# Weight splits taken apart on GpSimd, and another order of work around and behind the last scores

## The diff under test

On GpSimd the split of a pair of experts' weights falls into `round_w12` and `rest_of_w12`. The rounding of pair 2 comes ahead of the first channel terms, the remainders of expert 4 ahead of the first gates and those of expert 5 behind them; `lo_done` counts experts instead of pairs. The values of the second half are copied by VectorE in place of ScalarE. `choose_tiles` of the row table comes one step sooner. Behind the last scores ScalarE, VectorE and TensorE take the `du`, ranking and places of pair 2 sooner, turn tile 0 later, and take the gates and places of pair 3 at other points of the first tiles.

```diff
--- before.py
+++ after.py
@@ -601,20 +601,28 @@
                                    bo_rows[:, :].rearrange("t (a d) -> t a d", a=1).to_broadcast([T, HALF, D]),
                                    ALU.add).then_inc(xbo_done, 1)
 
-            def split_w12(q):
+            def round_w12(q):
 
                 if q == 0:
                     pool.wait_ge(in_w12[0], 16)
                     pool.wait_ge(in_w12[1], 16)
-                pieces = [(e, i) for e in (2 * q, 2 * q + 1) for i in range(2)]
-                for e, i in pieces:
-                    last = pool.tensor_copy(w12_hi[:, e, HID * i:HID * i + HID], w12_nat[:, e, i, :])
+                for e in (2 * q, 2 * q + 1):
+                    for i in range(2):
+                        last = pool.tensor_copy(w12_hi[:, e, HID * i:HID * i + HID], w12_nat[:, e, i, :])
                 last.then_inc(hi_done, 1)
-                pool.wait_ge(hi_done, q + 1)
-                for e, i in pieces:
+
+            def rest_of_w12(e):
+
+                pool.wait_ge(hi_done, e // 2 + 1)
+                for i in range(2):
                     last = pool.tensor_tensor(w12_lo[:, e, HID * i:HID * i + HID], w12_nat[:, e, i, :],
                                               w12_hi[:, e, HID * i:HID * i + HID].bitcast(F32), ALU.subtract)
                 last.then_inc(lo_done, 1)
+
+            def split_w12(q):
+                round_w12(q)
+                rest_of_w12(2 * q)
+                rest_of_w12(2 * q + 1)
 
             def late_slots():
                 pool.wait_ge(k_low, 2)
@@ -678,11 +686,13 @@
             split_w12(0)
             late_slots()
             split_w12(1)
+            round_w12(2)
             channel_terms(0)
             add_output_bias(1)
             repeat_du(0)
+            rest_of_w12(4)
             carry_gates(0)
-            split_w12(2)
+            rest_of_w12(5)
             split_w12(3)
             channel_terms(1)
             pool.wait_ge(fill_out, 16)
@@ -755,14 +765,12 @@
                 act.wait_ge(du_done, u + 1)
                 nc.scalar.activation(pay[:, batches(u), 1, 0:D], pay[:, batches(u), 0, 0:D], ACT.Copy).then_inc(pay_du, 1)
 
-            def copy_v(half):
-                bank = ps_u[:, :] if half else ps_s[1][:, 0:512]
-                act.wait_ge(v_mm, half + 1)
+            def copy_v():
+                act.wait_ge(v_mm, 1)
                 act.wait_ge(c_zero, 1)
-                first = HALF * QC * half
                 nc.scalar.activation(
-                    v_pad[:, first:first + HALF * QC, :].rearrange("j n (r x) -> j n r x", x=32 + DH)[:, :, :, 0:DH],
-                    bank.rearrange("j (n r d) -> j n r d", r=QR, d=DH), ACT.Copy).then_inc(v_cp, 1)
+                    v_pad[:, 0:HALF * QC, :].rearrange("j n (r x) -> j n r x", x=32 + DH)[:, :, :, 0:DH],
+                    ps_s[1][:, 0:512].rearrange("j (n r d) -> j n r d", r=QR, d=DH), ACT.Copy).then_inc(v_cp, 1)
 
             def exps(n, first, end):
                 b, z = n // 2, n % 2
@@ -837,12 +845,10 @@
             act.wait_ge(c_slots, 1)
             copy_q(0)
             slots()
-            copy_v(0)
+            copy_v()
             for n in range(STEPS):
                 if n == 1:
                     copy_q(1)
-                if n == 6:
-                    copy_v(1)
                 if n % 4 == 0 and n >= 8:
                     copy_duT((n - 8) // 4)
                 if n % 4 == 1 and n >= 9:
@@ -862,29 +868,29 @@
                     copy_probsT_half(n - 2, 1)
                 exps(n, QC, 2 * QC)
             copy_probsT_half(STEPS - 2, 1)
+            copy_duT(2)
             copy_probsT_half(STEPS - 1, 0)
             spread_inverses(B - 1)
-            copy_duT(2)
             first_residual(3)
             copy_invT(4)
             repeat_du(2)
+            tanh_gap(2)
             round_x(0)
             first_residual(4)
-            tanh_gap(2)
             round_x(1)
             repeat_du(3)
+            tanh_tile(0)
             copy_duT(3)
-            tanh_tile(0)
             round_x(2)
             for t in range(1, TILES + 2):
+                if t == 2:
+                    tanh_gap(3)
                 if t < TILES and t != FIRST:
                     tanh_tile(t)
                 if t == 1:
                     repeat_du(4)
                 if t >= 2:
                     weigh_tile(t - 2)
-                if t == 2:
-                    tanh_gap(3)
                 if t - 1 < TILES:
                     copy_turned(t - 1)
                 if t == FIRST:
@@ -932,6 +938,13 @@
                 nc.vector.tensor_tensor(hT[:, part, :], bank.rearrange("d (b t) -> d b t", b=HALF),
                                         cond_bias[:, part].rearrange("d (b a) -> d b a", a=1)
                                         .to_broadcast([D, HALF, T]), ALU.add).then_inc(hT_cp, 1)
+
+            def late_values():
+
+                dve.wait_ge(v_mm, 2)
+                nc.vector.tensor_copy(
+                    v_pad[:, HALF * QC:2 * HALF * QC, :].rearrange("j n (r x) -> j n r x", x=32 + DH)[:, :, :, 0:DH],
+                    ps_u[:, :].rearrange("j (n r d) -> j n r d", r=QR, d=DH)).then_inc(v_cp, 1)
 
             def invert_sums(b):
                 dve.wait_ge(exp_done, 2 * b + 2)
@@ -1194,10 +1207,12 @@
                     diffuse((m - 8) // 4)
                 if m % 4 == 1 and m >= 9:
                     rank_experts((m - 9) // 4)
+                if m == 6:
+                    late_values()
                 if m == STEPS - 2:
                     rate_tiles()
+                    choose_tiles()
                 if m == STEPS - 1:
-                    choose_tiles()
                     tabulate_first()
                 row_max(m, 0)
                 if m % 4 == 2 and m >= 6:
@@ -1223,19 +1238,19 @@
                 if m >= 2 and not second_half_by_act(m - 2):
                     copy_probsT_half(m - 2, 1)
             diffuse_along(2)
+            diffuse(2)
             copy_probsT_half(STEPS - 2, 0)
-            diffuse(2)
             norm_y(3)
             invert_sums(B - 1)
             count_first()
+            what_first_leave()
             copy_probsT_half(STEPS - 1, 1)
-            what_first_leave()
+            rank_experts(2)
             norm_y(4)
-            rest_of_x(0)
-            rank_experts(2)
+            find_places(2)
             diffuse_along(3)
             diffuse(3)
-            find_places(2)
+            rest_of_x(0)
             diffuse_along(4)
             diffuse(4)
             rest_of_x(1)
@@ -1247,7 +1262,7 @@
                 if t == FIRST:
                     rest_of_x(SECOND)
                 silu(t)
-                if t == 2:
+                if t == 1:
                     find_places(3)
                 gate_hidden(t)
                 if t == 3:
@@ -1477,7 +1492,7 @@
                 if j == 0:
                     pe.wait_ge(x_hi, g + 1)
                 if t == 0:
-                    pe.wait_ge(lo_done, 4)
+                    pe.wait_ge(lo_done, E)
                     pe.wait_ge(exp_done, STEPS)
                 if t == 1:
 
@@ -1613,22 +1628,22 @@
             transpose_probs_half(STEPS - 2, 0)
             weigh_values(STEPS - 3)
             transpose_probs_half(STEPS - 2, 1)
+            transpose_du(2)
             start_residual(3)
             transpose_probs_half(STEPS - 1, 0)
             transpose_probs_half(STEPS - 1, 1)
-            transpose_du(2)
+            score_experts(2)
+            end_residual(3)
             weigh_values(STEPS - 2)
-            end_residual(3)
             transpose_inverses(4)
             weigh_values(STEPS - 1)
-            turn_x(0)
-            score_experts(2)
-            laplace_tokens(3)
+            positions(2)
             start_residual(4)
             end_residual(4)
+            laplace_tokens(3)
+            turn_x(0)
             turn_x(1)
             laplace_tokens(4)
-            positions(2)
             experts[0] = load_expert(0)
             expert_up(0, experts[0])
             experts[1] = load_expert(1)
@@ -1638,16 +1653,17 @@
                 if t < TILES:
                     if t == FIRST + E:
                         experts[t] = load_expert(t)
+                    if t == 2:
+                        expert_down(0, experts[0])
+                        positions(3)
                     if t != FIRST:
                         expert_up(t, experts[t])
                     if t + 1 < TILES and t + 1 != FIRST + E:
                         experts[t + 1] = load_expert(t + 1)
-                if t >= 2:
+                if t > 2:
                     expert_down(t - 2, experts[t - 2])
                 if t == 1:
                     score_experts(3)
-                if t == 2:
-                    positions(3)
                 if t - 1 < TILES:
                     turn_hidden(t - 1)
                 if t == 1:
```

## The computation

```python
def cond(x, cat, W, b):                       # a matrix chosen for each batch
    return einsum('bsd,bdh->bsh', x, W[cat]) + b[cat][:, None, :]

def attn(x, ...):                             # 16 heads of 8, folded to rank 32
    q, k, v = heads(x @ Wq.T + bq), heads(x @ Wk.T + bk), heads(x @ Wv.T + bv)
    scores = einsum('bhir,bhjr->bhij', q @ Wq_lsr, k @ Wk_lsr) * scale   # causal
    return merge(softmax(scores) @ v) @ Wo.T + bo

def cond2(y, zX, zY, zR):                     # du
    return zX * lap_x(y) + zY * lap_y(y) + zR * y * (1.0 - y)

def ffn(x, Wg, W1, W2, W3):                   # x is du here
    top_vals, top_idx = top_k(x @ Wg, 2)
    w = softmax(top_vals)
    return sum over the two e of  w_e * ((silu(x @ W1[e]) * (x @ W2[e])) @ W3[e])

x = x + attn(cond(x, cat, W, b), ...)
x = x + ffn(cond2(x, zX, zY, zR), Wg, W1, W2, W3)
```

## Where the time went without the edit

| | |
|---|---|
| median of 3 runs | 148.11 us (148.01 to 149.47) |
| the profiled execution | 147.57 us, span 145.8 us |
| PE / DVE / ACT / POOL busy | 125.2 / 96.3 / 90.9 / 94.3 us |
| mean granted TensorE clock | 0.921 of full speed |
| chain that ended last | PE 49%, POOL 17%, issue 12%, ACT 6%, DMA 5%, DVE 5% |

### One profiled run, no edit

The page is one execution under the profiler, slowest core; times in us unless marked ns, Lnnn a source line. Parts: engine busy times, 40 slices in busy tenths (PEclk is TensorE's granted clock), DMA queues, the critical chain, the costliest instruction groups (busy, mean ns, idle before and its releaser), DMA issues.

```text
span 145.8 us, 3590 instructions
## 1 busy us (share of the span) xinstructions
PE 125.2 (86%) x1023; PEld 85.5 (59%) x1023; DVE 96.3 (66%) x270; ACT 90.9 (62%) x384; POOL 94.3 (65%) x167
## 2 busy tenths in 40 slices
PE   5999998999999996599998988899789999996100
PEld 5987534656655662437466765576567878874000
DVE  4947669885998872955469776687556676684003
ACT  0323899998889996486287641576456777765100
POOL 6988869999650999753723076667785765666500
PEclk9999999999999999955569999999999999999755
DMA  3659996789995000110100221111554311331042
GB/s 81 189 120 306 183 290 202 278 274 278 342 327 159 2 4 0 37 37 4 55 21 18 57 63 35 55 35 42 131 145 102 112 55 39 94 112 41 0 144 74
DMA packets 13357, 16.57 MB, mean 114 GB/s; under 512 B 2196, under 2 KB 12056, under 8 KB 13241
## 3 DMA queue, kind: packets, MB, share of 16 engines
q1 hardware_dynamic: 10009, 13.27, 31.1%
q0 software_dynamic: 1632, 2.24, 6.2%
q10 hardware_dynamic: 1696, 0.82, 1.9%
HBM read 13.31 MB, written 9.59 MB: 157 GB/s over the span
## 4 chain that ended last, share of the span: by engine, by line
PE 49%; POOL 17%; issue 12%; ACT 6%; DMA 5%; DVE 5%; SPq 3%; POOLq 0%; DVEq 0%
POOL y_lines L668 10%; PE ps_s L1332 9%; PE ps_t L1348 9%; PE ps_m L1366 5%; PE ps_u L1520 4%; POOL w_lo L615 4%; ACT probs L776 4%; PE ps_s L1328 3%; SPq L465 3%; DMA w_nat<-y_lines 2%; POOL w_hi L611 2%; DMA x_tiles<-sorted_du 2%; DMA y_lines<-xT,x_tiles 1%; PE ps_s L1459 1%; PE ps_s L1278 1%
## 5 line engine op out<-in xcount | busy, mean ns | idle before, releaser
L776 ACT ACTIVATE probs<-ps_s,neg_max 128x128 f32<-128x128 f32 x128 | 45.8, 420 | 6.7 <-DVE neg_max L903 6.6
L776 ACT ACTIVATION_READ_ACCUMULATOR probs<-ps_s,neg_max 128x1 f32 x128 | 32.4, 260 | 0.0
L668 POOL DMA_INDIRECT y_lines<-w_nat,x_tiles x24 | 23.8, 992 | 11.9 <-issue 8.3
L903 DVE TENSOR_REDUCE neg_max<-ps_s 128x4 f32<-128x512 f32 x32 | 20.8, 684 | 9.2 <-PE ps_s L1332 8.9
L661 POOL DMA_INDIRECT sorted_du<-pay,place_i x16 | 15.7, 982 | 8.6 <-DVE place_i L1007 3.9
L1348 PE MATMUL ps_t<-ident,probs 128*128 128x128 f32 x128 | 19.5, 297 | 0.5 <-DVE probsT L911 0.4
L1332 PE MATMUL ps_s<-k_slot,qT 32*128 32x512 f32 x64 | 19.9, 702 | 0.0
L1514 PE MATMUL ps_t<-w_sb,hiddenT 128*128 (+1 forms) x100 | 16.9, 292 | 2.2 <-ACT hiddenT L821 1.8
L1514 PEld LDWEIGHTS ps_t<-w_sb,hiddenT 128*128 128x128 f32 x100 | 13.5, 190 | 8.7 <-issue 6.5
L1348 PEld LDWEIGHTS ps_t<-ident,probs 128*128 128x128 f32 x128 | 15.3, 151 | 4.0 <-issue 3.8
L911 DVE COPY probsT<-ps_t 128x512 f32<-128x512 f32 x26 | 16.7, 667 | 1.3 <-PE ps_t L1348 1.2
(11 more groups left out here) (269 smaller groups left out, 249.2 us busy)
## 6 DMA issues: line engine op xcount, KB each, us to landing
sorted_du<-blank_rows SPq DMA_DIRECT2D x1, 5850.0 KB, 22.3
w_nat<-in_L_ffn_W_dram SPq DMA_DIRECT2D x2, 1024.0 KB, 8.9
x_tiles<-sorted_du SPq DMA_DIRECT2D x25, 65.0 KB, 1.9
w_nat<-y_lines SPq DMA_DIRECT2D x3, 256.0 KB, 3.0
x_nat<-in_x_dram SPq DMA_DIRECT2D x2, 256.0 KB, 3.5
cond_w_sb<-in_L_cond_W_dram SPq DMA_DIRECT2D x6, 64.0 KB, 2.5
y_lines<-w_nat,x_tiles POOLq DMA_INDIRECT x24
out_dram<-x_nat SPq DMA_DIRECT2D x3, 128.0 KB, 1.9
```

The source lines that it names most:

```text
L668: pool.indirect_dma_start(out=y_lines, out_offset=bass.IndirectOffsetOnAxis(ap=x_tile(t)[:, D:D + 1].bitcast(I32), axis=0), in_=y_tile(t), ...
L776: last = nc.scalar.activation(probs[:, n % 3, i, :], ps_s[z][:, T * i:T * i + T], ACT.Exp, bias=neg_max[:, z, i:i + 1], accum_out=row_sum[ ...
L903: nc.vector.tensor_reduce(neg_max[:, n % 2, QC * i:QC * i + QC], s_bank(n, i).rearrange("i (c j) -> i c j", c=QC), AX, ALU.max, negate=True)\
```

## A guess before measuring

TensorE was taken to set the pace through the scores: 2.8 us of hole plus 6.3 us of low clock make 9.1 us, with 0.5 us from the order behind the scores 9.6 us, giving 138.5 us, range 136.5 to 143.5.

## On the chip

The kernel now needs 5.2% less time.

The changed kernel took 141.0 us (median; 140.45 to 144.27) against 148.79 us for the kernel before in the same comparison: a ratio of 0.9481, interval 0.94 to 0.9562. The profiled execution took 141.49 us with a span of 139.8 us (145.8 before) and a mean granted clock of 0.947 (0.921 before). Executions more than 1.5% above the fastest of the same kernel are left out of the ratios, but not out of the medians.

A forecast was written before the change was run, and what follows sets the result against it.

The forecast's parts named there:

- The main cause: Scores, step 12: GpSimd's channel terms of pair 1 come 2.8 us sooner, closing TensorE's hole of about that size.
- the size of the hole: TensorE in step 12 of the scores: some 2.8 us without work in the 4.00 us from 56 on.
- The low clock's share: Two steps from 61.60 to 75.05 us: 6.3 us too many at 3.6 us a step, saved if the clock stays up.
- 0.5 us more from the order behind the scores: Behind the last scores: pair 2 ranked and pair 3's places found sooner, both scatters start earlier, estimated 0.5 us.

## Looking back

### Why the prediction was right, and where it missed

The forecast was 138.5 us with a range of 136.5 to 143.5; the kernel took 141.0 us (ratio to before 0.9481, interval 0.94 to 0.9562).

**The main cause, as forecast.** Before the change GpSimd split two pairs of expert weights ahead of the channel terms of batch pair 1, and TensorE stood still for 2.8 us in step 12 of the attention (busy 1.22 us of the 4.00 from 56 on), then worked at a granted clock of 0.50 (1.2 GHz) from about 61 until near 75 us. Moving 2.8 us of the splits into GpSimd's waits removes both. With that move alone the kernel took 141.02 us (ratio 0.9471); with everything but that move it took 149.2 us against 147.23 us before (ratio 1.0178). The channel terms ended 2.6 us sooner, and the size of the hole was right: five steps shrank from 20.74 to 17.98 us, 2.8 us.

**The hole and its clock are two costs.** With the hole filled by 22 transposes of the identity and nothing else changed, the du was as late as before, the clock stayed at 1.00, and step 15 came 5.5 us sooner. So the clock was lost because TensorE ran dry, and it cost about twice the hole. This agrees with the Trainium skill, "TensorE: Matmul & The Clock Gate", section "What's actually happening", by which the clock is set by how busy TensorE has been of late; its section "HAM oscillation — how this bites in real kernels" describes the same loss from waits that come back again and again, where here a single wait did it.

**The low clock's share was set a little too high.** I took 3.6 us for a step at the full clock and so 6.3 us for the two steps behind the hole. They take 7.68 us, not 7.2 (4.18 and 3.50: the first holds 0.75 us of small matmuls for the ranks of pair 1); the saving is 5.8 us (13.45 to 7.68).

**The step that failed: 0.5 us more from the order behind the scores.** The forecast had the new order there start both scatters a little earlier. The changed kernel was 8.3 us ahead at the last scores and 9.1 us ahead at `hidden` of tile 0 (the product silu(x W1) (x W2) of the first tile), but only 5.3 us ahead at the second part of the row table, by which the later tiles are loaded, and 6.0 us in the span of the profiled executions (7.8 us in the medians). I had read the list only for what comes sooner. VectorE now takes the places of pair 3 (the rows that its tokens are scattered to) ahead of `hidden` of tile 1 and waits 1.59 us for them; TensorE runs dry between small steps, and the granted clock is 0.82, 0.76 and 0.67 in the three windows from 78 to 90 us where the stage had 1.00 before. With TensorE's gaps filled the kernel took 139.49 us, with pair 3's steps back in their old places 139.1 us, both at a clock of 1.00 there. Both are 1.5 to 1.9 us below the 141.0 us, with ratio intervals that overlap (0.9308 to 0.9522 and 0.9272 to 0.9445, against 0.94 to 0.9562), so a give-back of 1 to 2 us is likely and its size uncertain. Most of it goes by way of the clock: at a full clock the two orders are 0.4 us apart in the span. There the new order does find the places of pair 3 sooner, by 0.5 us; in the changed kernel they come 1.0 us later than with the old order. Why the profiled kernel lost its clock near 80 us, ahead of the first step whose order differs from that of the 139.1 us kernel and behind the same gaps, stays open.

**What I did not see: a second hole that the rest of the change closes.** With GpSimd's move alone TensorE waited 1.96 us in the last step of the attention: VectorE computed the row table ahead of the last row maxima, just when GpSimd, no longer late, ran the channel terms of pair 2. An operation on 8 numbers took 1.18 us and ended with GpSimd's (69.90 and 69.89 us). In the changed kernel, with a part of the row table's work (`choose_tiles`) a step sooner, it took 0.19 us, the row maxima started 1.2 us behind the start of the scores' last matmuls instead of 3.4, and that hole is gone. The two kernels take the same time (141.02 and 141.0 us); that this saving and the loss at the first tiles cancel each other is inferred and was not measured. The Trainium skill, "SBUF — State Buffer", section "Who interferes with whom", has the mechanism: a VectorE instruction with two SBUF inputs contends with a GpSimd instruction that reads SBUF, and the later one waits until the other is done. The end times agree with that, here, in another execution of this kernel (70.47 and 70.45 us) and with the hole of step 12 filled (73.34 and 73.31 us), but it is not the whole of it: the operation began inside one GpSimd operation and was held until the end of the next, and the one ahead of it, with a single input, took 0.60 us against 0.32 in the changed kernel. No run here took the GpSimd operations away, so this cause is argued and not shown.

### What to carry to other kernels

A wait of TensorE is priced with the stretch of low clock behind it, read from the rows: here 2.8 us of hole and 5.8 us of clock. Where the late input can't come sooner, filling the wait with idle transposes brought the scores three steps later 5.5 us forward, and the whole kernel from 149.07 to 145.0 us. A single trace does not tell whether a kernel keeps its clock: look at several executions. When one engine's work moves sooner, look at what it now runs beside, and price a new order by the waits it opens as well as by what it brings forward.

### What the runs showed of the hardware that I had not expected

The clock does not follow from the length of one hole, and not from the kernel either. With GpSimd's move alone it stayed at 1.00 behind 1.96 us without work in one execution (140.16 us; TensorE busy 2.15 us of the 4.00 from 70 on) and fell behind 1.94 us in another, on another chip (143.84 us; busy 2.06 us of the same 4.00, clock 0.60 from 74 to 78 us). On that chip three executions of this kernel had a mean clock of 0.965 to 0.969 and two 0.928 and 0.929. With the hole of step 12 filled it fell behind 1.98 us (0.74 in the window from 74 to 78 us). It also fell near 80 us in the changed kernel, after gaps of no more than 0.6 us each, and did not behind the same gaps with pair 3's steps back. What tells these cases apart no run here shows.

A VectorE instruction that GpSimd seems to hold up shows no wait in the profile. The time is in its own duration: 1.18 us for an operation on 8 numbers with GpSimd's move alone, 0.54 in the kernel before and 0.19 in the changed one.
